# A two-layer attention and mixture-of-experts block on eight cores: weight casts queued in one run, raw loads behind the tokens, channel means first, gates in four products, the second routing in two halves

## The chip, the cores and the metric

One Trainium2 chip, all 8 cores. Each core computes one of the eight images by itself; nothing is exchanged between cores. The metric is the device time of the slowest core in microseconds (us). The profile shows one execution on its slowest core.

## The reference, cut to what matters

Each image is 128 channels by 256 pixels (16 x 16). The four steps below are chained, each behind a normalisation over the channels of a pixel (the one over groups is not used).

```python
x = x + deformable_attention(norm(x))     # 1: 8 heads, 16 sampled positions
t = tokens(x)
t = t + moe0(norm(t))                     # 2: 8 experts of 512 hidden units, best 2 of 8
x = image(t)
x = x + channel_attention(norm(x))        # 3: max d and mean e of each channel
t = t + moe1(norm(t))                     # 4: as 2, the shares by softmax

# 3, of each image, channels c and j
y = d[:, None] * d[None, :] + e[:, None] * e[None, :]
y = softmax(y, axis=-1)
f = alpha * (d @ y) + beta * (e @ y)      # added to every pixel of channel j

# 2 and 4, every expert on every token, weighted by its share (0 where it is not chosen)
logits = t @ gate
for e in range(8):
    out += share[:, e] * (gelu(t @ w1[e] + b1[e]) @ w2[e] + b2[e])
```

## The kernel before

Channels or tokens stand on the 128 partitions. The program for each engine is written out by hand and runs in the order written; semaphores tie the engines together. TensorE is PE, VectorE is DVE, ScalarE is ACT, GpSimd is POOL, and SyncE is SP, which only issues DMAs.

**The products.** Every large product is made in three parts so that it keeps its precision: each operand is split into a rounded high part (float32r) and the rest, and `three` (L446) adds high x high, low x high and high x low. So each weight is needed as a high part `wh` and a low part `wl`.

**The weights.** There are 16 experts in all (8 in each of two layers, numbered 0 to 15 here) of 512 KB. SP loads each as it is into one of `RAW = 6` slots of `raw` (L319), and a slot is loaded again when the low parts of the expert that was in it are done. An expert has two pieces, 2e (first product) and 2e + 1 (second product), 32 pieces in all. High parts of the pieces 0 to 9 are rounded by ACT (L579); those of the experts 5 to 15 come by eleven casting DMAs that POOL issues (L954, `weights_hi` of POOL), straight from the weights in memory. Low parts are differences raw - high: DVE makes the pieces 0, 1, 2, 4 and 5 (L713), POOL the other 27 (L949, `weights_lo` of POOL), in the order `LO_POOL`. How many of them POOL makes at which place is set by tables: `POOL_LO`, `POOL_CASTS` and, within a layer, `POOL_LO_WINDOW` and `POOL_CASTS_WINDOW`.

**The start.** SP loads the tokens `xt_in` (L311), then the first raw expert, then the image `x_c` (L314), then five raw experts. ACT loads the first parameters, and the second part of the parameters (`par`, 249.5 KB, L688) once the tokens are in. PE runs 12 products on an idle tile (`keep_clock`, L339), then transposes the normalised tokens (L345). POOL adds the output bias to the image (`xb`, L983), for which it needs both parts of the parameters. DVE rounds the gates (L772), and PE multiplies keys and values (L380), for which they need the second part.

**A layer of experts.** The 32 slices of hidden units of a layer are 15 units of two slices and two of one. For each unit PE makes the hidden values (`hidden`, L447 to L449), ACT the gelu (L651), ACT or DVE the high part `hh` (L660, L891), DVE the low part `hl` (L893), and PE the second product (`output`). Unit u + 4 of the first product stands ahead of unit u + 1 of the second in PE's order. Six products of each layer are the gates (`logits`, L509 to L514). DVE picks the best two experts (`choose`) and makes the shares `comb` (`share_two` in layer 0, `share_all` in layer 1), which PE spreads over the partitions (L525, L532). `weigh` (L907) multiplies an expert's output by its shares into `prod`; POOL adds the experts 0 to 5 into `acc` (L975), DVE the last two (L922, L926). POOL's stage in a layer starts when the shares are done.

**Between the layers.** PE turns the sum back to tokens (L418 to L425), DVE takes statistics (L720, L722), POOL the root (L959), and then `channels` makes step 3: PE transposes the normalised tokens to channels (L430), takes the mean of each channel by a product (L432), ACT copies the mean (L624), PE turns mean and maximum into rows (L435, L437), ACT multiplies the means (L627), DVE adds the products of the maxima (L810).

Of the kernel before, what the change touches and what calls it, by code (L numbers as in the profile page):

```python
# [14 lines left out]
F32 = mybir.dt.float32  # L15
F32R = mybir.dt.float32r
# [50 lines left out]
LO_POOL = (3, 6, 8, 7, 10, 9, 12, 11, 14, 13, 15) + tuple(range(16, 24)) + (24, 26, 25, 28, 27, 30, 29, 31)  # L67
# [6 lines left out]
POOL_CASTS = dict(softmax=2, norm1=5)  # L74
POOL_LO = dict(softmax=1, acc=1, norm2=2, chexp=1, norm3=2)
POOL_LO_WINDOW = ((3, 2, 2, 2, 2, 0), (3, 2, 2, 2, 0, 0))
POOL_CASTS_WINDOW = ((0, 1, 1, 1, 1, 0), (0, 0, 0, 0, 0, 0))
# [4 lines left out]
ROUTE_AT = [0, 1]  # L82
# [24 lines left out]
def metaformer(nc, x, xt, params, weights_in, out):  # L107
    ctx = ExitStack()
    with ctx:
# [22 lines left out]
        gate_hi = sb("gate_hi", [P, 2, E], F32R)  # L132
        gate_lo = sb("gate_lo", [P, 2, E], F32R)
# [118 lines left out]
        gate_mm, shift_done, ex_done, comb_done = sem("gate_mm"), sem("shift_done"), sem("ex_done"), sem("comb_done")  # L252
# [57 lines left out]
        def _(sp):  # L310
            sp.dma_start(xt_in[:], xt).then_inc(xt_in_done, 16)  # L311
            for e in range(2 * E):
# [20 lines left out]
        def _(pe):  # L333
# [79 lines left out]
            def channels():  # L413
# [14 lines left out]
                for t in range(TT):  # L428
                    pe.wait_ge((xn0_done, xn1_done)[t], 3)
                    transpose(tile(pB, t), xn[:, t], ident).then_inc(xnc_mm, 1)  # L430
                for t in range(TT):
                    mm(pH[0][:, P:P + 1], xn[:, t], per_pixel[:], start=t == 0, stop=t == TT - 1).then_inc(mean_mm, 1)  # L432
# [18 lines left out]
            def experts(n):  # L451
# [53 lines left out]
                def logits():  # L505
# [5 lines left out]
                    for t in range(TT):  # L511
                        last = three(other[:, t * E:(t + 1) * E], tile(xh, t), tile(xl, t), gate_hi[:, n],
                                     gate_lo[:, n], True, True)
# [182 lines left out]
        def _(dve):  # L696
# [34 lines left out]
            def attention():  # L731
# [40 lines left out]
                link(nc.vector.tensor_copy(gate_hi[:], gates))  # L772
                tt(gate_lo[:], gates, gate_hi[:].bitcast(F32), ALU.subtract).then_inc(dve_const, 1)
# [47 lines left out]
            def experts(n):  # L821
# [13 lines left out]
                def choose():  # L835
                    dve.wait_ge(gate_mm, n + 1)
                    link(nc.vector.tensor_copy(flat(logit[:]), other[:, 0:TT * E]))
# [27 lines left out]
                def share_all():  # L865


# [5 lines left out]
                    link(nc.vector.reciprocal(down[:], down[:]))  # L873
# [37 lines left out]
                for k in range(UNITS):  # L911
                    split(k)
                    if k == ROUTE_AT[n]:
                        (share_two, share_all)[n]()
                    if WEIGH_AFTER <= k < UNITS - 2 and (k - WEIGH_AFTER) % 2 == 0:
                        weigh((k - WEIGH_AFTER) // 2)
# [21 lines left out]
        def _(pool):  # L938
# [22 lines left out]
            def experts(n):  # L961

                pool.wait_ge(comb_done, n + 1)
                for e in range(E - 2):
                    weights_hi(POOL_CASTS_WINDOW[n][e])
# [90 lines left out]
```

## Time and profile before

| | |
|---|---|
| time, 3 runs | 90.8, 91.03 (median), 91.93 us |
| the profiled execution: its own time | 91.05 us |
| its span, first to last instruction of the slowest core (core 7) | 89.3 us |
| spans of all cores | 88.4 to 89.3 us |
| busy share of the span: PE, DVE, ACT, POOL | 88%, 69%, 67%, 59% |
| granted TensorE clock, as share of full speed | 0.993 to 1.000 |
| moved by DMA | 15.86 MB |

The profiled execution is 0.02 us above the median of the runs; 1.75 us of it lie outside the span. PE's busy share counts the products on the idle tile too (18.6 us of them), which do no work for the result. A row of the timeline has a start, a length, the engine, the line, the operation and how many are merged, and in brackets how long the engine stood idle before it and what ended that. Lines are those of the kernel before.

### The profile page before, as it was taken

How to read it: one execution, taken by the hardware profiler on the slowest of the kernel's cores; microseconds unless marked ns; L12 is line 12 of the kernel's file. 1: busy time of each engine (PE TensorE's matmuls, PEld its weight loads, DVE VectorE, ACT ScalarE, POOL GpSimd, SP SyncE). 2: the span in 40 equal slices, each digit the busy share in tenths (PEclk: the TensorE clock that was granted, in tenths of full speed). 3: DMA queues.
4: the chain of work that ended last, by engine and by line, in shares of the span. 5: the costliest groups of instructions: out<-in, count | busy, mean ns of one | idle time of the engine just before them, and what ended most of it. 6: DMA issues, size and time to landing. Idle time of an engine off the chain costs nothing.

```text
span 89.3 us, 1691 instructions; the slowest of 8 cores (88.4 to 89.3 us)
## 1 busy us (share of the span) xinstructions
PE 78.4 (88%) x550; PEld 64.0 (72%) x550; DVE 61.6 (69%) x171; ACT 59.7 (67%) x140; POOL 52.4 (59%) x60
## 2 busy tenths in 40 slices
PE   5977976989999999999998498689999899999950
PEld 2314634654799989999997545337998899999940
DVE  1063489857797736579977863556687799998790
ACT  4105697593799999999798012825998985867800
POOL 1030004467705899999999368486007999998300
PEclk9999999999999999999999999999999999999997
DMA  1969999809999999999999960710000092000001
GB/s 15 179 193 320 285 300 329 316 9 255 250 310 297 286 327 310 360 296 307 363 308 272 325 222 2 180 62 0 0 0 2 1 252 112 0 0 0 0 0 59
DMA packets 4920, 15.86 MB, mean 178 GB/s; under 512 B 552, under 2 KB 1200, under 8 KB 4912
## 3 DMA queue, kind: packets, MB, share of 16 engines
q1 hardware_dynamic: 3040, 9.58, 36.6%
q0 software_dynamic: 1584, 5.77, 21.7%
q10 hardware_dynamic: 288, 0.41, 2.1%
q8 instruction: 4, 0.07, 0.3%
q14 instruction: 4, 0.03, 0.2%
HBM read 15.62 MB, written 0.14 MB: 177 GB/s over the span
## 4 chain that ended last, share of the span: by engine, by line
PE 32%; POOL 24%; issue 14%; DVE 11%; ACT 11%; DMA 4%; POOLq 0%; DVEq 0%; ACTq 0%
POOL wl L949 14%; POOL acc L975 5%; DMA xt_in<-in_xt 4%; ACT pH L651 4%; PE pY L447 4%; PE pY L449 4%; PE pY L448 4%; PE pH L447 3%; POOL rstd L959 3%; PE pH L448 3%; PE pH L449 3%; ACT hh L660 2%; DVE xn L729 2%; POOL wh L954 2%; PE pH L479 1%
## 5 line engine op out<-in xcount | busy, mean ns | idle before, releaser
L949 POOL TENSOR_TENSOR wl<-raw,wh 128x512 fp32r<-128x512 f32 x27 | 34.2, 1286 | 13.7 <-DVE comb L881 5.6
L651 ACT ACTIVATE pH<-pH,par 128x256 f32<-128x256 f32 x60 | 24.0, 450 | 4.8 <-PE pH L449 3.2
L893 DVE TENSOR_TENSOR hl<-pH,hh 128x512 fp32r<-128x512 f32 x30 | 20.3, 690 | 6.6 <-ACT hh L660 4.7
L339 PE MATMUL pH<-idle 128*128 128x512 bf16 x64 | 18.6, 427 | 0.9 <-DVE idle L928 0.9
L447 PE MATMUL pY<-hh,wh 128*128 128x256 f32 x64 | 18.5, 289 | 0.6 <-DVE hl L893 0.6
L449 PE MATMUL pY<-hl,wh 128*128 128x256 f32 x64 | 18.0, 281 | 0.0
L448 PE MATMUL pY<-hh,wl 128*128 128x256 f32 x64 | 17.9, 279 | 0.0
L447 PE MATMUL pH<-xh,wh 128*128 128x256 f32 x56 | 16.0, 286 | 0.0
L448 PE MATMUL pH<-xh,wl 128*128 128x256 f32 x56 | 15.8, 283 | 0.0
L449 PE MATMUL pH<-xl,wh 128*128 128x256 f32 x56 | 15.8, 282 | 0.0
L660 ACT ACTIVATE hh<-pH 128x512 fp32r<-128x512 f32 x20 | 12.0, 599 | 1.7
L447 PEld LDWEIGHTS pY<-hh,wh 128*128 128x128 f32 x64 | 12.1, 189 | 1.0 <-POOL wl L949 0.6
L339 PEld LDWEIGHTS pH<-idle 128*128 128x128 bf16 x64 | 6.9, 111 | 7.6 <-issue 2.8
L448 PEld LDWEIGHTS pY<-hh,wl 128*128 128x128 f32 x64 | 12.1, 189 | 0.0
L449 PEld LDWEIGHTS pY<-hl,wh 128*128 128x128 f32 x64 | 12.0, 188 | 0.0
L448 PEld LDWEIGHTS pH<-xh,wl 128*128 128x128 f32 x56 | 10.7, 190 | 0.0
L449 PEld LDWEIGHTS pH<-xl,wh 128*128 128x128 f32 x56 | 10.7, 190 | 0.0
L447 PEld LDWEIGHTS pH<-xh,wh 128*128 128x128 f32 x56 | 10.6, 189 | 0.0
L573 ACT ACTIVATE xn<-xn,rstd 128x128 f32<-128x128 f32 x4 | 1.6, 402 | 10.3 <-POOL rstd L959 10.3
L907 DVE SCALAR_TENSOR_TENSOR prod<-pY,par,cb 128x256 f32<-128x256 f32 x16 | 7.6, 477 | 1.0 <-ACT cb L645 0.9
L959 POOL TENSOR_TENSOR rstd<-mv,half 128x2 f32<-128x2 f32 x4 | 2.9, 713 | 8.8 <-DVE mv L722 8.8
L975 POOL TENSOR_TENSOR acc<-acc,prod 128x256 f32<-128x256 f32 x10 | 7.3, 734 | 1.1 <-DVE prod L907 0.9
(213 smaller groups left out, 118.9 us busy)
## 6 DMA issues: line engine op xcount, KB each, us to landing
raw<-in_weights SPq DMA_DIRECT2D x16, 512.0 KB, 7.9
wh<-in_weights POOLq DMA_DIRECT2D x11, 512.0 KB, 8.8
cb<-comb_rows SPq DMA_DIRECT2D x2, 384.0 KB, 4.5
par<-in_params ACTq DMA_DIRECT2D x1, 249.5 KB, 9.1
par<-in_params ACTq DMA_DIRECT2D x1, 152.0 KB, 3.9
xt_in<-in_xt SPq DMA_DIRECT2D x1, 128.0 KB, 3.7
x_c<-in_x SPq DMA_DIRECT2D x1, 128.0 KB, 6.5
out<-x_moe SPq DMA_DIRECT2D x1, 128.0 KB, 1.7
```

Of the source, the lines that this page charges most:

```text
L339: mm(pH[1][:], idle[:].to_broadcast([P, P]), idle[:].to_broadcast([P, 4 * P]), start=True, stop=True)
L447: mm(bank, hi, mh, start=first, stop=False)
L448: mm(bank, lo, mh, start=False, stop=False)
L449: return mm(bank, hi, ml, start=False, stop=last)
L651: last = fn(one, one, ACT.Gelu, bias=col(f"b1_{n}")[:, t:t + 1])
L660: fn(ring(hh, K), unit_bank(u), ACT.Copy).then_inc(hi_act, 1)
L729: ts(xn[:, 0], src[0], mv[:, 0, 0:1], rstd[:, 0:1], ALU.subtract, ALU.mult).then_inc(xn0_done, 1)
L893: tt(ring(hl, K), unit, ring(hh, K).bitcast(F32), ALU.subtract).then_inc(lo_done, 1)
L907: stt(prod[:, e % 2], pY[e % 2][:, 0:PIX], col(f"b2_{n}")[:, e:e + 1], cb[:, e], ALU.add, ALU.mult)\
L949: tt(w_rows(wl, i), raw_rows(i), w_rows(wh, i).bitcast(F32), ALU.subtract).then_inc(w_lo["pool"], 1)
L959: tt(rstd[:], mv[:, :, 1], half[:], ALU.pow).then_inc(root_done, 1)
L975: tt(acc[:], (resid[n] if e == 0 else acc)[:], prod[:, e % 2], ALU.add).then_inc(acc_done, 1)
```

## The change

1. **Casts.** All eleven casting DMAs of POOL are issued ahead of layer 0: two behind the first low piece as before, nine behind the root of the second normalisation (five before). The table that put four of them between POOL's additions in layer 0 is gone.
2. **Order of low pieces.** POOL makes piece 7 ahead of piece 8.
3. **Raw loads.** SP waits until the tokens `xt_in` have landed before it issues the first raw load; the image and all raw loads stand behind that wait.
4. **Channel means.** In `channels` PE takes the means ahead of the transposes.
5. **Gates.** The gates' high and low parts lie side by side in one tile, so one product by the tokens' high part makes both (16 columns); with the product of the tokens' low part by the gates' high part that is four products instead of six. DVE adds the two parts from PSUM by a reduction where it copied before.
6. **Second routing.** `share_all` of layer 1 is cut in two: the part up to the reciprocal stands behind `split(0)`, the rest behind `split(1)`. Before, all of it stood behind `split(1)`.

```diff
-LO_POOL = (3, 6, 8, 7, 10, 9, 12, 11, 14, 13, 15) + ...
+LO_POOL = (3, 6, 7, 8, 10, 9, 12, 11, 14, 13, 15) + ...
-POOL_CASTS = dict(softmax=2, norm1=5)
+POOL_CASTS = dict(softmax=2, norm1=9)
-POOL_CASTS_WINDOW = ((0, 1, 1, 1, 1, 0), (0, 0, 0, 0, 0, 0))
-ROUTE_AT = [0, 1]
-        gate_hi = sb("gate_hi", [P, 2, E], F32R)
-        gate_lo = sb("gate_lo", [P, 2, E], F32R)
+        gate_parts = sb("gate_parts", [P, 2, 2, E], F32R)
...
             sp.dma_start(xt_in[:], xt).then_inc(xt_in_done, 16)
+            sp.wait_ge(xt_in_done, 16)
             for e in range(2 * E):
...
                 for t in range(TT):
                     pe.wait_ge((xn0_done, xn1_done)[t], 3)
+                    mm(pH[0][:, P:P + 1], xn[:, t], per_pixel[:], start=t == 0, stop=t == TT - 1).then_inc(mean_mm, 1)
+                for t in range(TT):
                     transpose(tile(pB, t), xn[:, t], ident).then_inc(xnc_mm, 1)
-                for t in range(TT):
-                    mm(pH[0][:, P:P + 1], xn[:, t], per_pixel[:], start=t == 0, stop=t == TT - 1).then_inc(mean_mm, 1)
...
                     for t in range(TT):
-                        last = three(other[:, t * E:(t + 1) * E], tile(xh, t), tile(xl, t), gate_hi[:, n],
-                                     gate_lo[:, n], True, True)
+                        mm(other[:, 2 * t * E:2 * (t + 1) * E], tile(xh, t), gate_parts[:, n],
+                           start=True, stop=False, skip_group_check=True)
+                        last = mm(other[:, 2 * t * E:(2 * t + 1) * E], tile(xl, t), gate_parts[:, n, 0],
+                                  start=False, stop=True, skip_group_check=True)
...
-                    link(nc.vector.tensor_copy(flat(logit[:]), other[:, 0:TT * E]))
+                    parts = other[:, 0:2 * TT * E].rearrange("p (t a e) -> p t e a", t=TT, a=2)
+                    link(red(logit[:], parts, AX, ALU.add))
...
                     tt(both[:], is1[:], is2[:], ALU.add)
-                    link(nc.vector.reciprocal(down[:], down[:]))
+                    nc.vector.reciprocal(down[:], down[:]).then_inc(down_done, 1)
+
+                def share_all_ends():
+                    dve.wait_ge(down_done, 1)
                     link(tt(up[:], up[:], down[:], ALU.mult))
...
                     split(k)
-                    if k == ROUTE_AT[n]:
+                    if k == 0:
                         (share_two, share_all)[n]()
+                    if k == 1 and n == 1:
+                        share_all_ends()
...
                 for e in range(E - 2):
-                    weights_hi(POOL_CASTS_WINDOW[n][e])
                     weights_lo(POOL_LO_WINDOW[n][e])
```

The next two lists are POOL's order from the root of the second normalisation to the third addition of layer 0, before and then now (`w_in3` and the like are the landings of raw slots, `w_hi` the pieces that ACT rounded, `w_cast5` the landing of the cast of expert 5; "x5" are five equal rows).

```order
L959 TENSOR_TENSOR rstd<-mv,half 128x2 [waits var_done]
L954 DMA wh<-in_weights 128x1024 x5
L949 TENSOR_TENSOR wl<-raw,wh 128x512 [waits w_hi,w_in3,comb_done]
L949 TENSOR_TENSOR wl<-raw,wh 128x512 [waits w_hi,w_in4]
L949 TENSOR_TENSOR wl<-raw,wh 128x512 [waits w_hi,w_in3]
L975 TENSOR_TENSOR acc<-resid,prod 128x256 [waits resid_done,prod_done]
L954 DMA wh<-in_weights 128x1024
L949 TENSOR_TENSOR wl<-raw,wh 128x512 [waits w_cast5,w_in5]
L949 TENSOR_TENSOR wl<-raw,wh 128x512 [waits w_hi,w_in4]
L975 TENSOR_TENSOR acc<-acc,prod 128x256 [waits acc_done,prod_done]
L954 DMA wh<-in_weights 128x1024
```

```order
L965 TENSOR_TENSOR rstd<-mv,half 128x2 [waits var_done]
L960 DMA wh<-in_weights 128x1024 x9
L955 TENSOR_TENSOR wl<-raw,wh 128x512 [waits w_hi,w_in3,comb_done]
L955 TENSOR_TENSOR wl<-raw,wh 128x512 [waits w_hi,w_in3]
L955 TENSOR_TENSOR wl<-raw,wh 128x512 [waits w_hi,w_in4]
L980 TENSOR_TENSOR acc<-resid,prod 128x256 [waits resid_done,prod_done]
L955 TENSOR_TENSOR wl<-raw,wh 128x512 [waits w_cast5,w_in5]
L955 TENSOR_TENSOR wl<-raw,wh 128x512 [waits w_hi,w_in4]
L980 TENSOR_TENSOR acc<-acc,prod 128x256 [waits acc_done,prod_done]
```

Four casts moved from between the additions to the run ahead of the layer, and the piece of slot 4 changed places with the second of slot 3.

The next two lists are DVE's order in layer 1 from its first low part `hl` to the shares `comb`, before and then now (`is`, `up`, `down`, `both`, `den` are small tiles of the routing).

```order
L893 TENSOR_TENSOR hl<-pH,hh 128x512 [waits hi_act,y_mm,dve_step]
L893 TENSOR_TENSOR hl<-pH,hh 128x512 [waits hi_act,y_mm]
L852 TENSOR_TENSOR is<-par,top_at 128x16
L853 TENSOR_TENSOR is<-par,top_at 128x16
L870 TENSOR_SCALAR up<-ex 128x16 [waits ex_done]
L871 TENSOR_SCALAR down<-ex 128x16
L872 TENSOR_TENSOR both<-is 128x16 [waits dve_step]
L873 RECIPROCAL down<-down 128x16
L874 TENSOR_TENSOR up<-up,down 128x16 [waits dve_step]
...
L881 TENSOR_TENSOR comb<-up,rden 128x16 [waits cb_mm,dve_step]
```

```order
L897 TENSOR_TENSOR hl<-pH,hh 128x512 [waits hi_act,y_mm,dve_step]
L854 TENSOR_TENSOR is<-par,top_at 128x16
L855 TENSOR_TENSOR is<-par,top_at 128x16
L871 TENSOR_SCALAR up<-ex 128x16 [waits ex_done]
L872 TENSOR_SCALAR down<-ex 128x16
L873 TENSOR_TENSOR both<-is 128x16 [waits dve_step]
L874 RECIPROCAL down<-down 128x16
L897 TENSOR_TENSOR hl<-pH,hh 128x512 [waits hi_act,y_mm]
L878 TENSOR_TENSOR up<-up,down 128x16 [waits down_done]
...
L885 TENSOR_TENSOR comb<-up,rden 128x16 [waits cb_mm,dve_step]
```

Six small operations moved from behind the second `hl` to ahead of it; six stay behind it.

## Rows read from the trace of the kernel before

**Rows 1.** Spans of the cores (mean granted clock behind), one of eight.

```profile
core 2: 88.8 us, clock 1.000
```

**Rows 2.** DMA issues: size, us from issue to landing; then landings of all casts.

```profile
par<-in_params ACTq DMA_DIRECT2D x1, 249.5 KB, 9.1
...
xt_in<-in_xt SPq DMA_DIRECT2D x1, 128.0 KB, 3.7
...
DMA to landing us min/median/max: 7.2/8.8/16.0
```

**Rows 3.** Timeline of core 7, the start: PE, POOL and DVE.

```profile
0.93 5.28 PE L339 MATMUL pH<-idle 128*128 128x512 bf16 x12 [0.93 <-DVE idle L928]
...
6.92 0.41 PE L345 MATMUL pH<-par,xn 128*128 128x128 f32 x2 [0.70 <-DVE xn L729]
...
10.19 0.49 DVE L753 SCALAR_TENSOR_TENSOR dist<-th,par 128x128 f32<-128x128 f32 x2 [1.12 <-ACT th L595]
...
13.80 0.90 POOL L983 TENSOR_TENSOR xb<-x_c,par 128x256 f32<-128x256 f32 x1 [7.41 <-DMA par<-in_params]
...
14.15 0.59 DVE L772 CAST gate_hi<-par 128x16 fp32r<-128x16 f32 x1
```

**Rows 4.** Timeline of core 2, the first transposes.

```profile
5.99 0.41 PE L345 MATMUL pH<-par,xn 128*128 128x128 f32 x2 [0.22 <-DVE xn L729]
```

**Rows 5.** Timeline of core 4, the rounding of the gates.

```profile
13.92 0.18 DVE L772 CAST gate_hi<-par 128x16 fp32r<-128x16 f32 x1 [0.48 <-DMA par<-in_params]
```

**Rows 6.** Timeline of core 7, POOL in layer 0.

```profile
21.32 2.69 POOL L954 DMA_DIRECT2D wh<-in_weights  x5
27.07 1.29 POOL L949 TENSOR_TENSOR wl<-raw,wh 128x512 fp32r<-128x512 f32 x1 [3.06 <-DVE comb L863]
29.38 2.52 POOL L949 TENSOR_TENSOR wl<-raw,wh 128x512 fp32r<-128x512 f32 x2 [1.01 <-ACT wh L579]
...
32.54 0.58 POOL L954 DMA_DIRECT2D wh<-in_weights  x1
...
48.54 1.27 POOL L949 TENSOR_TENSOR wl<-raw,wh 128x512 fp32r<-128x512 f32 x1
```

**Rows 7.** Timeline of core 7, DVE at the end of both layers, PE behind the first.

```profile
45.24 0.47 DVE L907 SCALAR_TENSOR_TENSOR prod<-pY,par,cb 128x256 f32<-128x256 f32 x1
...
48.69 1.40 DVE L922 TENSOR_TENSOR acc<-acc,prod 128x256 f32<-128x256 f32 x1 [0.37 <-POOL acc L975]
...
85.63 0.43 DVE L922 TENSOR_TENSOR acc<-acc,prod 128x256 f32<-128x256 f32 x1
...
50.23 0.46 PE L418 MATMUL pA<-par,acc 128*128 128x128 f32 x2 [1.56 <-DVE acc L922]
```

**Rows 8.** Timeline of core 7, PE: first product of unit 6 in layer 0.

```profile
30.85 0.28 PE L447 MATMUL pH<-xh,wh 128*128 128x256 f32 x1
```

**Rows 9.** Timeline of core 7, the channel attention: PE, DVE.

```profile
53.40 0.44 PE L430 MATMUL pB<-par,xn 128*128 128x128 f32 x2
53.67 0.50 PE L432 MATMUL pH<-per_pixel,xn 128*128 128x1 f32 x4
...
55.36 0.35 DVE L810 SCALAR_TENSOR_TENSOR scores_c<-pA,de,mean_part 128x128 f32<-128x128 f32 x1 [1.06 <-ACT mean_part L627]
```

**Rows 10.** Timeline of core 7, layer 1: gates and routing on PE and DVE.

```profile
61.52 0.17 PE L447 MATMUL pA<-gate_hi,xh 128*128 128x8 f32 x1
...
62.11 0.36 PE L447 MATMUL pH<-xh,wh 128*128 128x256 f32 x1
...
65.43 0.17 DVE L852 TENSOR_TENSOR is<-par,top_at 128x16 f32<-128x16 f32 x1
...
66.25 0.18 DVE L874 TENSOR_TENSOR up<-up,down 128x16 f32<-128x16 f32 x1
...
67.16 0.17 DVE L881 TENSOR_TENSOR comb<-up,rden 128x16 f32<-128x16 f32 x1
```

**Rows 11.** Waits in layer 1, longest first: us in total, times, longest.

```profile
PEld pA L532 <- DVE comb L881: 0.2, 1, 0.2
```

More of the change, by code:

```diff
@@ L64 @@
 LO_ON = ["dve" if i in LO_DVE else "pool" for i in range(PIECES)]
-LO_POOL = (3, 6, 8, 7, 10, 9, 12, 11, 14, 13, 15) + tuple(range(16, 24)) + (24, 26, 25, 28, 27, 30, 29, 31)
+LO_POOL = (3, 6, 7, 8, 10, 9, 12, 11, 14, 13, 15) + tuple(range(16, 24)) + (24, 26, 25, 28, 27, 30, 29, 31)
 LO_POOL = tuple(i for i in LO_POOL if LO_ON[i] == "pool")
@@ L251, in metaformer @@
         xT_mm, x_hi, x_lo, resid_done = sem("xT_mm"), sem("x_hi"), sem("x_lo"), sem("resid_done")
-        gate_mm, shift_done, ex_done, comb_done = sem("gate_mm"), sem("shift_done"), sem("ex_done"), sem("comb_done")
+        gate_mm, shift_done, ex_done, down_done, comb_done = (sem("gate_mm"), sem("shift_done"), sem("ex_done"),
+                                                              sem("down_done"), sem("comb_done"))
         cb_mm, cb_sb = sem("cb_mm"), sem("cb_sb")
@@ L771, in attention @@
                 gates = par[:, COL["gate0"][0]:COL["gate1"][1]].rearrange("p (l e) -> p l e", l=2)
-                link(nc.vector.tensor_copy(gate_hi[:], gates))
-                tt(gate_lo[:], gates, gate_hi[:].bitcast(F32), ALU.subtract).then_inc(dve_const, 1)
+                link(nc.vector.tensor_copy(gate_parts[:, :, 0], gates))
+                tt(gate_parts[:, :, 1], gates, gate_parts[:, :, 0].bitcast(F32), ALU.subtract).then_inc(dve_const, 1)
                 dve.wait_ge(kv_mm, 1)
```

## The prediction, made before the changed kernel ran

> **What bounds the kernel now.** I read the page's busy shares first: PE is busy for 88% of the span, but with the products on the idle tile in it, so the share says little. The spans of the cores came next, since the time is that of the slowest: core 7 has 89.3 us, core 2 has 88.8 us [rows 1]. Then the timeline of the start on both cores, and of core 7 from there on, with one question at each stretch: which wait ends last there? Four answers matter.
>
> At the start PE runs twelve products on the idle tile until 6.2 us and its transposes begin at 6.92 us, 0.70 us of idle time before them ended by DVE's normalised tokens [rows 3], because the tokens took 3.7 us to land [rows 2]. On core 2 the transposes begin at 5.99 us [rows 4]. In the layers PE is nearly solid, so only what shortens PE's own stream or a gap in it counts there. Behind layer 0 PE waits 1.56 us for one addition on DVE that takes 1.40 us; the same operation takes 0.43 us behind layer 1 [rows 7]. It began 0.15 us after POOL began a low piece of 1.27 us, and 0.37 us late because POOL's last addition was late [rows 6, 7]. In the channel attention DVE waits 1.06 us for the product of the means [rows 9].
>
> **The change part by part.** The sum is made against the profiled execution's own 91.05 us (span 89.3 us, 1.75 us around it); it stands 0.02 us above the median of the runs.
>
> *Raw loads behind the tokens.* With only the tokens and the first parameters on their way, I expect the tokens to land early enough for PE's idle products to end last, as on core 2: 6.92 - 5.99 = 0.93 us on core 7, nothing on core 2 [rows 3, 4]. From below: the tokens land no earlier, 0. I take 0.9. The raw loads start some 2 us later. What hides that: the first of them is wanted only when ACT is through with the offsets, and the page's slices show the DMA engines at rest between the first six raw loads and the casts, so the lateness does not pile up; without that cover each microsecond of lateness at ACT's first rounding is a microsecond of the chain.
>
> *Parameters earlier.* ACT issues their second part when the tokens are in, so 1 us earlier on core 7, and now with hardly any raw loads queued ahead. They took 9.1 us [rows 2], and two things wait for them. POOL's `xb` began at 13.80 us and held the rounding of the gates on DVE: 0.59 us on core 7, where `xb` ran beside it, against 0.18 us on core 4, where the gates came first [rows 3, 5]. That is 0.41 us ahead of the keys. If the parameters land by 9 us or so, `xb` is gone by then: a gain of 0.41. But `xb` then runs at about 9 us, where the offsets' chain (10.19 us on DVE [rows 3], 9.3 us when shifted by 0.9) stands on both of its sides. By rows a meeting costs 0.41 (the gates) to 0.97 (the addition, 1.40 - 0.43 [rows 7]). So between -0.6 and +0.41; I take +0.2, nearer to the gain, as `xb` needs only 0.9 us [rows 3] and DVE has gaps there.
>
> That row can be weighed against a rule. The Trainium skill (SBUF — State Buffer, Who interferes with whom) says that a DVE operation with two inputs in SBUF and a GpSimd operation that reads SBUF never share: the second to issue waits until the first has ended. The gates' row agrees (0.59 us, ending as `xb` does). By the rule a meeting in the offsets' chain costs up to the whole of `xb`, 0.90 us, and the sum would be 88.3 + 0.2 + 0.9 = 89.4 us; by the gates' row it would be 88.9.
>
> *Casts and piece 7 (POOL, layer 0).* POOL issues five casts in 2.69 us [rows 6], 0.54 us each; four more end at 21.32 + 9 x 0.54 = 26.2 us. It then waited until 27.07 us for the shares, 3.06 us of idle time [rows 6], so the four are hidden with 0.9 us to spare; if that cover is gone, each 0.5 us delays POOL's stage alone. In the stage four casts go (0.58 us each [rows 6], 2.3 us), and so does the 1.01 us in which POOL waited for ACT's rounding of piece 8 [rows 6]: piece 7 was rounded long before. Together 3.3 us less. POOL cannot use all of it: expert 5's addition needs `prod`, which DVE ends at 45.24 + 0.47 = 45.7 us [rows 7]. So that addition ends at about 46.45, and the low piece behind it at 46.45 + 1.27 = 47.7 us, where it began at 48.54 [rows 6]. DVE's addition wants to begin at 48.69 - 0.37 = 48.32 us. It then meets nothing: 0.37 + (1.40 - 0.43) = 1.34 us [rows 7]. PE stands behind it with nothing else to do, so it is on the path. Bounds 0 (POOL still there) and 1.34; I take 1.3.
>
> Casts that are issued early also share the DMA engines with raw loads earlier. The pieces of the casts moved are used in layer 1 only, and raw loads lie many microseconds ahead of POOL, so I cost that at nothing; the price without that cover is in the rivals.
>
> *Channel means.* The mean's products begin at 53.67 us, 0.27 us after the transposes [rows 9], and now take their place. The maximum, which comes from the transposes, is late by about as much, and must end before DVE's product of both; there were 1.06 us of idle time to take it [rows 9]. Bounds 0 and 0.27; I take 0.25.
>
> *Gates.* Six products take 62.11 - 61.52 = 0.59 us [rows 10], 0.1 each whatever the columns, I assume; two fewer are 0.2 us of PE's stream in each layer. In layer 0 ACT is late a few units on, so I take 0.1 of it (0 to 0.2); in layer 1 see below. The reduction in place of a copy is one small operation for another (0.17 us for sixteen columns [rows 10]).
>
> *Second routing.* From the first mark at 65.43 us to the cut at 66.25 us there are 0.82 us [rows 10]. They move into a time in which DVE waits for ACT's second high part, so the shares, done at 67.16 + 0.17 = 67.33 us, come some 0.75 us earlier. PE reached its transposes of the shares 0.2 us before they were done [rows 11]. That 0.2 and the 0.2 of the gates make 0.4 us; more only if something behind also moves. Bounds 0.2 and 0.8, the upper one if the next wait of PE, also behind ACT and DVE, goes as well.
>
> *The sum.* Core 7: 0.9 + 0.2 + 1.3 + 0.25 + 0.1 + 0.4 = 3.15 us, to a span of 86.15. Core 2 has no 0.9 to gain: 88.8 - 2.25 = 86.55 us. It began 0.93 us earlier than core 7 [rows 3, 4] and ended only 0.5 us earlier [rows 1], so it loses 0.4 us later on, which is not touched. The slowest core becomes one like it: 86.55 + 1.75 = 88.3 us.
>
> **The rivals.**
>
> *A. The addition still meets POOL.* If POOL runs more than 0.6 us later than worked out (47.7 against 48.32), the low piece is still there. For it: casts or raw loads that land late in a busier DMA. Against it: POOL waited for no load in the whole stage. Time 88.3 + 1.3 = 89.6 us. Chance 0.14.
>
> *B. The start gives nothing.* The tokens land as late as before and `xb` meets the offsets' chain: on core 7 all of 1.1 us goes and 0.6 is lost, 91.05 - 2.05 + 0.6 = 89.6 us. For it: on core 7 the tokens took 3.7 us [rows 2] although their load was issued first. Against it: nothing else can be in their way now. Chance 0.12.
>
> *C. Casts fill POOL's DMA queue: slower.* Seven casts were issued with none landed, without a longer issue [rows 6]. Eleven may be too many: if the queue holds seven, the last one waits until the fourth has landed, issued at about 21.9 us and landing 8.8 to 16.0 us later [rows 2], at 30.7 to 37.9 us. POOL makes piece 6 only behind that, and PE needs it at 30.85 us for unit 6 [rows 8]; in the middle (34.3 us, 0.6 for the issue left, 1.29 for the piece) PE waits 34.3 + 0.6 + 1.3 - 30.85 = 5.3 us. The 1.3 is lost too: 88.3 + 1.3 + 5.3 = 94.9 us. It is slower than before from a wait of 1.5 us, so from a POOL free later than 31 us. Against it: no sign of any limit in the rows. Chance 0.05.
>
> *D. More than worked out.* The rest of the 0.41, and the second wait in layer 1 as well: 88.3 - 0.2 - 0.4 = 87.7 us, or less if core 2's loss goes too. Chance 0.14.
>
> **How the numbers follow.** The forecast, 88.3 us give or take 0.7, has 0.55. The range for 8 in 10 reaches from 87.0, just below what core 7 would have with every upper bound taken (0.93 + 0.41 + 1.34 + 0.27 + 0.2 + 0.8 = 3.95 us, so 87.1), over D, A and B, to 90.2, where A and half of B's 1.3 come together. Two per cent, about what a measurement of this kernel can tell from no change, is 1.8 us: the line is at 89.2 us. The forecast (nearly all of it) and D lie below: 0.55 x 0.95 + 0.14, and a little of A and B, 0.72. A and B, and C where the wait is short, lie within 2%: 0.23. Slower by more is C with a long wait and what I have not seen: 0.05.
>
> **What would show it.** Right: transposes at about 6.0 us on every core; the gates' rounding at 0.18 us; nine casts in about 4.9 us, over before the shares; the addition behind layer 0 at 0.43 us with no low piece beside it; PE's transposes of the shares without a wait. Wrong: a POOL row of casts much longer than 0.54 us each, a wait of POOL or PE for a load in layer 0, ACT waiting for a raw load before 19 us, `xb` beside the offsets' chain with a longer DVE operation, or a span that still follows the landing of the tokens.

## The result, and the profile after

The changed kernel takes 88.35 us in the median (88.1 to 88.8), the kernel before 91.04 us on the same chip: the ratio is 0.970, 95% interval 0.967 to 0.973. That is faster by more than 2%, and 0.05 us from the forecast of 88.3 us. Not every term behind the forecast came out as worked out, and the sections below say which. One run of gates_back and two of raw0_first, in which some cores were granted a lower clock, are left out of the times below.

Each stretch was read from the timelines of all eight cores, start to start, of one profiled execution. "First product" is the start of the first product of layer 0 (L478, before L479), "layer 0" runs from there to the start of `x_moe`, "to scores" from there to `scores_c`, "the end" from `xl` of layer 1 to the end of the span. From `scores_c` to that `xl` it was 5.33 us in both kernels.

| median of the eight cores, us | before | after | gain |
|---|---|---|---|
| first product, median (latest core) | 22.30 (22.77) | 21.64 (22.07) | 0.66 (0.70) |
| layer 0 | 27.82 | 26.42 | 1.40 |
| to scores | 4.77 | 4.51 | 0.26 |
| the end | 28.57 | 28.29 | 0.28 |

The latest first product and the slowest span belong to core 7 before and to core 1 after: 89.3 us became 86.5 us. The spans of three cores in the changed kernel, as in [rows 1]:

```profile
core 1: 86.5 us, clock 1.000
core 2: 86.0 us, clock 1.000
...
core 7: 86.3 us, clock 0.997
```

**The start.** Core 7's timeline, to be held against [rows 3]: its transposes moved from 6.92 to 6.14 us, the distances from 10.19 to 9.41, and the rounding of the gates takes 0.17 us, because `xb` is over by 11.84 us.

```profile
6.14 0.41 PE L344 MATMUL pH<-par,xn 128*128 128x128 f32 x2 [0.98 <-DVE xn L730]
9.41 0.49 DVE L754 SCALAR_TENSOR_TENSOR dist<-th,par 128x128 f32<-128x128 f32 x2 [1.12 <-ACT th L596]
...
11.23 0.61 POOL L988 TENSOR_TENSOR xb<-x_c,par 128x256 f32<-128x256 f32 x1 [5.62 <-DMA x_c<-in_x]
...
13.50 0.17 DVE L773 CAST gate_parts<-par 128x16 fp32r<-128x16 f32 x1
```

The page's list of DMA issues (of core 1) answers to [rows 2]: the second part of the parameters lands 7.3 us after its issue in place of 9.1, the tokens after 2.8 in place of 3.7. Those of [rows 2] are of core 7, so the ranges over all cores say more: parameters 4.7 to 7.3 us in place of 9.0 to 10.2, tokens 2.6 to 3.0 in place of 2.7 to 3.7.

```profile
par<-in_params ACTq DMA_DIRECT2D x1, 249.5 KB, 7.3
...
xt_in<-in_xt SPq DMA_DIRECT2D x1, 128.0 KB, 2.8
```

There is a wait that the kernel before did not have. On cores 1, 3 and 5 ACT waits 0.5 to 0.7 us for raw expert 1, and cores 1 and 3 are the slowest (86.5 us) although their transposes began at 6.03 us, earlier than core 7's. The timeline of ACT on core 3:

```profile
13.82 1.15 ACT L580 ACTIVATE wh<-raw 128x512 fp32r<-128x512 f32 x2 [0.73 <-DMA raw<-in_weights]
```

And `xb` does meet the offsets' chain where its data are early. DVE and POOL on core 2:

```profile
9.04 0.61 POOL L988 TENSOR_TENSOR xb<-x_c,par 128x256 f32<-128x256 f32 x1 [3.73 <-DMA x_c<-in_x]
9.12 0.88 DVE L754 SCALAR_TENSOR_TENSOR dist<-th,par 128x128 f32<-128x128 f32 x2 [1.12 <-ACT th L596]
```

The same distances took 0.49 us on core 7 above. With the wait and the meetings, the time from the transposes to the first product is between 15.43 us (core 6) and 16.04 us (core 1).

**Layer 0.** POOL on core 1, to be held against [rows 6]. Nine casts go in one row, 0.53 us each, and are over 0.93 us before the shares; the wait of 1.01 us for ACT is gone; the last addition starts when `prod` is there, not when POOL is free.

```profile
20.62 4.80 POOL L960 DMA_DIRECT2D wh<-in_weights  x9
26.35 3.78 POOL L955 TENSOR_TENSOR wl<-raw,wh 128x512 fp32r<-128x512 f32 x3 [0.93 <-DVE comb L865]
...
44.98 0.74 POOL L980 TENSOR_TENSOR acc<-acc,prod 128x256 f32<-128x256 f32 x1 [0.42 <-DVE prod L911]
45.67 1.29 POOL L955 TENSOR_TENSOR wl<-raw,wh 128x512 fp32r<-128x512 f32 x1
```

The low piece ends at 46.96 us; DVE's addition comes 0.46 us later and takes 0.42 us, as behind layer 1. DVE on the same core, then PE, which waited 1.56 us here before [rows 7] and has no idle time in its row now:

```profile
47.42 0.42 DVE L928 TENSOR_TENSOR acc<-acc,prod 128x256 f32<-128x256 f32 x1
```

```profile
47.99 0.46 PE L417 MATMUL pA<-par,acc 128*128 128x128 f32 x2
```

**Channel attention and layer 1.** On core 7 DVE's wait ahead of `scores_c` fell from 1.06 us [rows 9] to 0.47, and what ends it is no longer ACT's scaled mean but PE's product of the maximum. The last operation of the shares of layer 1 starts 5.65 us behind `xl` in place of 6.47, and the wait of PE for them [rows 11] is not in the list of waits any more.

```profile
52.64 0.35 DVE L811 SCALAR_TENSOR_TENSOR scores_c<-pA,de,mean_part 128x128 f32<-128x128 f32 x1 [0.47 <-PE pA L436]
```

### The profile page after: what moved, and what is told of

Its sections match the earlier page's. It is cut to its first block, busy times and chain, and to the rows that moved or that the text cites. A ratio compares the mean times of both kernels' runs of the same rounds, so it can differ in the third digit from the quotient of the medians.

```text
span 86.5 us, 1683 instructions; the slowest of 8 cores (85.8 to 86.5 us)
## 1 busy us (share of the span) xinstructions
PE 78.2 (90%) x546; PEld 63.8 (74%) x546; DVE 60.4 (70%) x171; ACT 60.0 (69%) x140; POOL 52.0 (60%) x60
## 4 chain that ended last, share of the span: by engine, by line
PE 59%; DMA 14%; DVE 10%; ACT 6%; issue 3%; POOL 3%; SPq 1%; DVEq 0%; POOLq 0%
DMA raw<-in_weights 11%; PE pY L446 8%; PE pY L447 7%; PE pY L448 7%; PE pH L446 7%; PE pH L447 7%; PE pH L448 7%; DMA xt_in<-in_xt 3%; PE pH L338 3%; DVE hl L897 2%; POOL rstd L965 2%; PE pB L526 2%; ACT L568 1%; POOL wl L955 1%; PE pH L478 1%
## 5 line engine op out<-in xcount | busy, mean ns | idle before, releaser
L895 DVE CAST hh<-pH 128x512 fp32r<-128x512 f32 x10 | 6.9, 686 | 0.7 <-ACT pH L652 0.6
```

The source lines that it names most:

```text
L895: nc.vector.tensor_copy(ring(hh, K), unit).then_inc(hi_dve, 1)
```

## The experiments

Twelve more kernels ran, the changed one again and eleven variants of it, beside runs of the kernel before on the same chip (90.8 to 91.1 us). Their stretches, read as above:

| kernel | us | ratio to before, 95% interval | first product, median (latest) | layer 0 | to scores | the end |
|---|---|---|---|---|---|---|
| changed, first run | 88.35 | 0.970 (0.967 to 0.973) | 21.64 (22.07) | 26.42 | 4.51 | 28.29 |
| after_again | 88.28 | 0.968 (0.964 to 0.973) | 21.68 (21.99) | 26.42 | 4.52 | 28.28 |
| casts_back | 89.10 | 0.981 (0.978 to 0.983) | 21.60 (21.98) | 27.12 | 4.63 | 28.28 |
| order_back | 88.26 | 0.973 (0.971 to 0.976) | 21.70 (21.89) | 26.42 | 4.51 | 28.34 |
| piece_late | 88.95 | 0.979 (0.977 to 0.982) | 21.61 (21.79) | 27.07 | 4.63 | 28.37 |
| no_hold | 89.07 | 0.983 (0.980 to 0.986) | 22.06 (22.54) | 26.42 | 4.51 | 28.27 |
| means_back | 88.43 | 0.970 (0.966 to 0.975) | 21.59 (21.80) | 26.42 | 4.66 | 28.31 |
| gates_back | 88.44 | 0.970 (0.966 to 0.975) | 21.67 (21.91) | 26.52 | 4.52 | 28.34 |
| route_back | 88.60 | 0.971 (0.967 to 0.976) | 21.60 (21.99) | 26.42 | 4.52 | 28.55 |
| image_third | 88.42 | 0.974 (0.971 to 0.976) | 21.80 (22.18) | 26.42 | 4.52 | 28.28 |
| raw0_first | 88.78 | 0.976 (0.973 to 0.980) | 21.66 (22.48) | 26.42 | 4.52 | 28.29 |
| xb_later | 88.24 | 0.971 (0.969 to 0.974) | 21.50 (21.71) | 26.42 | 4.52 | 28.36 |
| xb_image | 88.56 | 0.974 (0.971 to 0.977) | 21.61 (22.18) | 26.43 | 4.52 | 28.26 |

The first product of one core differs by up to 0.6 us from run to run of the changed kernel; layer 0 and the way to the scores repeat within 0.04 us on all eight cores. So the stretches decide where the times can't. For casts_back, piece_late and no_hold the interval holds 0.98, so whether they are faster than the kernel before by 2% stays unclear; all others are.

**The theory** on trial is the prediction's: the start was held up by the raw loads beside the tokens, the addition behind layer 0 was held up by POOL's low piece beside it, and that piece was late because of the casts and of piece 8. The rivals stand with each run.

### Casts back between the additions

```diff
-POOL_CASTS = dict(softmax=2, norm1=9)
+POOL_CASTS = dict(softmax=2, norm1=5)
+POOL_CASTS_WINDOW = ((0, 1, 1, 1, 1, 0), (0, 0, 0, 0, 0, 0))
...
+                    weights_hi(POOL_CASTS_WINDOW[n][e])
```

> Changed kernel, but the last four casts of layer 0's hidden pieces stand between POOL's additions again; the order of the low pieces stays new. Theory (the casts' place is what took POOL out of the last addition): POOL again waits about 1.0 us for ACT ahead of the low pieces, its last low piece starts about 1 us later and meets the addition L928, which takes 0.9 to 1.4 us in place of 0.42; time 88.8 to 89.3. Rival (only the order of the low pieces counts, the casts' place is free): L928 0.4, time 88.35 within 0.2.

Measured: 89.10 us. Of the 1.30 us that layer 0 gained beside the gates (below), 0.70 are gone, and 0.12 us of the way to the scores too. The addition takes 1.27 us. But POOL's wait for ACT did not come back, though the theory had said it would: the low pieces stayed in their new order, and the row of three behind the shares has no gap (25.53 us, 3.78 long). POOL was late by its four casts alone, 0.57 us each. POOL, then DVE, on core 1:

```profile
25.53 3.78 POOL L956 TENSOR_TENSOR wl<-raw,wh 128x512 fp32r<-128x512 f32 x3 [3.04 <-DVE comb L866]
...
34.07 0.57 POOL L961 DMA_DIRECT2D wh<-in_weights  x1
...
46.30 1.28 POOL L956 TENSOR_TENSOR wl<-raw,wh 128x512 fp32r<-128x512 f32 x1
```

```profile
46.60 1.27 DVE L929 TENSOR_TENSOR acc<-acc,prod 128x256 f32<-128x256 f32 x1
```

### Piece 8 first again, casts ahead

```diff
-LO_POOL = (3, 6, 7, 8, 10, ...
+LO_POOL = (3, 6, 8, 7, 10, ...
```

> Changed kernel with all nine casts ahead, but the low piece that needs the later ACT piece first again. Theory (POOL has slack ahead of its additions once the casts are gone): the wait of about 1.0 us ahead of the low pieces comes back, the additions still wait for the products, time 88.35 within 0.2. Rival (the order was needed as well): the last low piece ends 1 us later, about 48.0, and reaches into the addition at 47.4, time 88.8 or more.

Measured: 88.26 us, layer 0 the same to 0.01 us. POOL's wait of 1.02 us for ACT is back, and it eats the waits of POOL's additions for the products, which shrink from 1.3 us (0.22, 0.63 and 0.42 on core 1) to 0.27. So of the two edits the casts' place is the one that carries the gain: with the casts ahead the order of the pieces is worth nothing. With the casts in the additions it is worth 0.6 us, the difference of layer 0 between casts_back and the kernel before (27.82 - 27.12), less 0.10 for the gates.

```profile
28.00 2.53 POOL L955 TENSOR_TENSOR wl<-raw,wh 128x512 fp32r<-128x512 f32 x2 [1.02 <-ACT wh L580]
...
44.30 0.74 POOL L980 TENSOR_TENSOR acc<-acc,prod 128x256 f32<-128x256 f32 x1 [0.27 <-DVE prod L911]
```

### The last low piece held beside the addition on purpose

```diff
+            pool.wait_ge(lo_done, UNITS)
             weights_lo(POOL_LO["acc"])
```

> Changed kernel, but POOL holds its last low piece until the last product of layer 0 is there, so that it runs beside the addition L928 on purpose; nothing of the chain of additions is touched. Theory (the addition itself is slowed by a POOL operation that runs beside it): L928 1.2 to 1.4 us in place of 0.42, time 89.1 to 89.4. Rival (the addition was late only because POOL's own addition was late): L928 0.42, time 88.35 within 0.2.

Measured: 88.95 us, layer 0 0.65 us longer, the way to the scores 0.12 us longer. POOL's own additions ran as in the changed kernel (the last one 22.91 us behind the first product of layer 0 in both, 44.25 - 21.34 and 44.98 - 22.07), so the rival falls. POOL, then DVE, on core 1:

```profile
44.25 0.74 POOL L980 TENSOR_TENSOR acc<-acc,prod 128x256 f32<-128x256 f32 x1 [0.41 <-DVE prod L911]
46.35 1.28 POOL L955 TENSOR_TENSOR wl<-raw,wh 128x512 fp32r<-128x512 f32 x1 [1.36 <-DVE hl L897]
```

```profile
46.70 1.21 DVE L928 TENSOR_TENSOR acc<-acc,prod 128x256 f32<-128x256 f32 x1
```

The addition ends at 47.91 us, 0.28 us after the low piece (46.35 + 1.28 = 47.63). In casts_back it ends 0.29 us after it (47.87 and 47.58), and in the kernel before 0.28 us after it (50.09 and 49.81, [rows 6, 7]). So it doesn't run slower beside POOL; it gets done only behind it. This is the rule that the prediction weighed: the Trainium skill (SBUF — State Buffer, Who interferes with whom) says that the two engines take turns on a shared pair of ports and that the second to issue blocks for the whole of the first. The three rows agree but for 0.14 us: alone the addition takes 0.42 us, and it ends 0.28 us behind the piece. The time stayed just below the 89.1 to 89.4 us expected: the addition grew by 0.79 us (1.21 - 0.42), and 0.65 of it reached `x_moe`.

### No wait of SyncE for the tokens

```diff
-            sp.wait_ge(xt_in_done, 16)
```

> Changed kernel without SyncE's wait for the tokens ahead of the raw loads of layer 0, so that these stand beside the tokens in the queues again, as before the change. Theory (the hold is what brought the start forward): tokens land at up to 3.7 us, second parameters at about 9, gates cast L773 0.5 to 0.6 us, the slowest core 0.8 to 1.1 us later, time 89.2 to 89.4, and ACT's wait for raw expert 1 is gone. Rival (the wait of 0.5 to 0.7 us for raw expert 1 that the hold brought on cores 1, 3 and 5 takes the gain back): time 88.6 or less.

Measured: 89.07 us. The parameters land 8.6 to 9.9 us after their issue again, the gates' rounding takes 0.58 us on five cores, ACT waits for no raw load, and the latest first product is at 22.54 us, 0.5 us later than with the wait. The stretches behind it are unchanged. So the hold is worth 0.5 us on the slowest core and 0.7 us of the time (0.8 against order_back on the same chip); the new wait for raw expert 1 doesn't take that back. It fell a little short of what was expected: tokens land up to 3.5 us after their issue, not 3.7. Core 4, PE, then POOL and DVE:

```profile
6.69 0.41 PE L343 MATMUL pH<-par,xn 128*128 128x128 f32 x2 [1.44 <-DVE xn L729]
...
13.34 1.13 POOL L987 TENSOR_TENSOR xb<-x_c,par 128x256 f32<-128x256 f32 x1 [7.18 <-DMA par<-in_params]
...
13.92 0.58 DVE L772 CAST gate_parts<-par 128x16 fp32r<-128x16 f32 x1
```

### The changed kernel again

> The changed kernel as it is, beside the three that follow, so that effects of a few tenths of a microsecond are read on one chip. Both theories: 88.35 within 0.3, and the same stretches as in its first profile: x_moe to scores_c 4.5 us, xl of layer 1 to the end of the span 28.2 us.

Measured: 88.28 us, with the same stretches.

### Channel means behind the transposes again

```diff
-                    mm(pH[0][:, P:P + 1], xn[:, t], per_pixel[:], ...).then_inc(mean_mm, 1)
-                for t in range(TT):
                     ...
+                for t in range(TT):
+                    mm(pH[0][:, P:P + 1], xn[:, t], per_pixel[:], ...).then_inc(mean_mm, 1)
```

> Changed kernel with the channel means behind the transposes of the channel stage again. Theory (ACT's scaled mean is then late for scores_c by what it was before): the end of x_moe to scores_c is 4.75 to 4.8 us in place of 4.51, time 0.27 above the changed kernel. Rival (the maximum has become the bound, so the means' place is free): 4.51 us and no change of time.

Measured: 4.66 us from `x_moe` to `scores_c`, 0.14 us more than with the means first, and not 0.27; the time is 0.15 us above after_again. Both theories miss. The wait is ACT's again, 1.06 us as in [rows 9]; core 7:

```profile
52.66 0.35 DVE L811 SCALAR_TENSOR_TENSOR scores_c<-pA,de,mean_part 128x128 f32<-128x128 f32 x1 [1.06 <-ACT mean_part L628]
```

With the means first the mean itself came only 0.17 us earlier (ACT's wait for it behind the normalised tokens fell from 0.82 to 0.65 us), and the transposes behind them began 0.46 us later, not 0.27, so that DVE waited 0.97 us for them in place of 0.53. The changed kernel's PE on core 7:

```profile
50.83 0.60 PE L429 MATMUL pH<-per_pixel,xn 128*128 128x1 f32 x4
51.29 0.42 PE L431 MATMUL pB<-par,xn 128*128 128x128 f32 x2
```

The other 0.12 us are those that casts_back and piece_late lost in this stretch: where the addition is late, PE's transposes of it come late, and DVE's statistics behind `x_moe` wait for them. So the means are worth 0.14 us and the addition 1.30 + 0.12.

### Six gate products and a copy again

```diff
-                        mm(other[:, 2 * t * E:2 * (t + 1) * E], tile(xh, t), gate_parts[:, n], ...)
-                        last = mm(other[:, 2 * t * E:(2 * t + 1) * E], tile(xl, t), gate_parts[:, n, 0], ...)
+                        last = three(other[:, t * E:(t + 1) * E], tile(xh, t), tile(xl, t),
+                                     gate_parts[:, n, 0], gate_parts[:, n, 1], True, True)
...
-                    link(red(logit[:], parts, AX, ALU.add))
+                    link(nc.vector.tensor_copy(flat(logit[:]), other[:, 0:TT * E]))
```

> Changed kernel with six gate products and a copy in place of four products and a reduction, in both layers; the routing of layer 1 stays in two halves. Theory (the gain of 0.43 us behind xl of layer 1 comes from both parts): the stretch from xl of layer 1 to the end is 0.15 to 0.3 us longer, layer 0 0 to 0.1 us longer, time 0.15 to 0.4 above the changed kernel. Rival 1 (the routing carries it all): no change in the stretch. Rival 2 (the gates carry it all): 0.4 to 0.5 longer.

Measured: 88.44 us, 0.16 above after_again; layer 0 0.10 us longer, the end 0.05 us longer by the medians, less than the theory's 0.15. The end holds the last transfer; read up to the last product of DVE in layer 1 it is cleaner: on core 7 this comes 25.41 us behind `xl` in the kernel before, 25.13 in the changed one and 25.21 with the gates back. So the gates are worth 0.08 us in layer 1, though PE's stream is shorter by the 0.22 us forecast (on core 7 the hidden product behind the gates starts 0.37 us after the first gate product, 0.59 us before, [rows 10]).

### Second routing in one piece again

```diff
-                    if k == 0:
+                    if k == n:
                         (share_two, share_all)[n]()
```

> Changed kernel with the whole second routing behind the second piece of layer 1 again, gates as in the changed kernel. Theory (both parts share the gain): the stretch from xl of layer 1 to the end is 0.15 to 0.3 us longer, comb of layer 1 about 0.9 us later, time 0.15 to 0.3 above the changed kernel. Rival 1 (the routing carries it all): 0.4 to 0.5 longer. Rival 2 (the products wait for something else than the shares): comb later, the stretch unchanged.

Measured: 88.60 us, 0.32 above after_again; the last operation of the shares 0.82 us later, the end 0.27 us longer, the last product 25.41 us behind `xl`, as in the kernel before. PE waits 0.3 us for the shares again (waits of the weight loads on core 7):

```profile
PEld pA L533 <- DVE comb L885: 0.3, 1, 0.3
```

So the whole 0.28 us hangs on the routing: with it in one piece the gates' 0.08 us are lost in front of the same wait. What the two expectations called a gain of 0.43 us set the end of core 7 before against that of core 1 after, with spans rounded to 0.1 us; the medians, and core 7 alone (28.57 and 28.29), give 0.28. The first rival of the routing, 0.4 to 0.5, rested on that figure; in kind it is what happened.

### Four edits at the start

`image_third` loads `x_c` behind raw expert 1, `raw0_first` issues raw expert 0 ahead of SyncE's wait, `xb_later` holds POOL's `xb` until DVE's `smp` is done, `xb_image` does the first and the third:

```diff
 image_third, xb_image
-                if e == 1:
+                if e == 2:
 raw0_first
-            sp.wait_ge(xt_in_done, 16)
...
+                if e == 1:
+                    sp.wait_ge(xt_in_done, 16)
 xb_later, xb_image
+            pool.wait_ge(smp_done, 1)
```

> Changed kernel with the image x_c loaded behind raw expert 1 in place of ahead of it. Theory (raw 1 is late because x_c stands ahead of it, 0.5 to 0.7 us of ACT's wait on the late cores): that wait is gone on all cores or under 0.2, the first product of layer 0 starts at 21.7 or earlier on the latest core in place of 22.0, time 88.0 (87.8 to 88.2). xb runs later and DVE's L754 takes 0.49 on all cores. Rival (the wait is set by the hold of SyncE, not by what stands between): the wait stays at 0.5, time 88.3.

Measured: the wait for raw 1 is gone on all cores, and raw 1 lands at 12.6 us at the latest in place of 13.95, which fits `x_c` ahead of it as the cause. And yet the latest first product is at 22.18 us, the time 88.42: the 88.0 us of the theory missed. `x_c` lands later, and `xb` has come to lie beside the rounding of the gates: 0.58 us on cores 0, 5 and 7. One meeting was traded for another. Core 5:

```profile
13.12 0.99 POOL L988 TENSOR_TENSOR xb<-x_c,par 128x256 f32<-128x256 f32 x1 [7.57 <-DMA x_c<-in_x]
```

```profile
13.56 0.58 DVE L773 CAST gate_parts<-par 128x16 fp32r<-128x16 f32 x1
```

> Changed kernel with the load of raw expert 0 issued ahead of SyncE's wait for the tokens, all others behind it. Theory (the raw loads, not the parameters, made the tokens late): tokens land up to 0.5 us later, at 3.2 to 3.6, ACT's wait for raw 1 is gone, and the two cancel: 88.3 within 0.25. Rival (one load is too little to delay the tokens): first product at 21.6 on the latest core, time 87.9.

Measured: 88.78 us, worse than either expected. ACT's wait for raw 1 is gone, as expected. But one raw load is enough to hold the tokens up: they land up to 3.5 us after their issue (core 5, transposes at 6.71 us), and `xb` still meets the distances (0.95 us on core 0).

> Changed kernel with POOL's xb held until the offsets' softmax has been read, so that it can't run beside DVE's distances L754. Theory (POOL's xb makes L754 0.51 to 0.88 us on the cores where x_c lands early): L754 0.49 on all cores, the first product up to 0.3 us earlier on cores 0, 2, 4 and 6; the time unchanged within 0.2, since the latest cores wait for raw expert 1 and not for this. Rival (the even cores set the time as often): 88.0 to 88.1. If L754 stays above 0.6 on the even cores, the meeting isn't its cause.

Measured: the distances take 0.49 us on all cores, and the latest first product is the earliest of all runs, 21.71 us. They were 0.49 in after_again too, where `xb` ran ahead of them or behind them, so this run alone doesn't show the cause. The first run does: on cores 0, 2, 4 and 6 `xb` ran beside them, and the first of the two distances took 0.31 to 0.68 us in place of 0.29 and ended 0.14 to 0.15 us behind `xb`. Nor are the distances the only place: on core 5 of after_again `xb` met `smp` (0.88 us, in place of 0.43). On cores 0, 2, 4 and 6 the first product moved by -0.11, 0, +0.09 and +0.38 us against the first run, so no gain there can be told from the scatter. Nor can the time, 88.24 us with a ratio of 0.971, be told from the changed kernel's. ACT still waited 0.31 and 0.22 us for raw 1 on cores 1 and 5, whose first products came at 21.61 and 21.35 us: a wait that short is absorbed. DVE on core 5 of after_again, then POOL and DVE on core 0 of xb_later:

```profile
10.83 0.88 DVE L762 TENSOR_TENSOR smp<-dist 128x256 f32<-128x256 f32 x1
```

```profile
9.20 0.49 DVE L754 SCALAR_TENSOR_TENSOR dist<-th,par 128x128 f32<-128x128 f32 x2 [1.12 <-ACT th L596]
...
10.65 0.43 DVE L762 TENSOR_TENSOR smp<-dist 128x256 f32<-128x256 f32 x1
...
11.25 0.96 POOL L989 TENSOR_TENSOR xb<-x_c,par 128x256 f32<-128x256 f32 x1 [5.85 <-DVE smp L762]
```

> Both edits, xb held and x_c behind raw expert 1. Theory: first product at 21.6 or earlier on the latest core, time 87.9 (87.7 to 88.1), the same as with x_c alone behind raw 1 within 0.15, as that already moves xb away. Rival (the held xb comes to lie beside the layer's first casts or low pieces and delays these): later than 88.1.

Measured: 88.56 us; the latest first product at 22.18 us. With `x_c` late, `xb` runs beside the gates' rounding on cores 3, 5 and 6 (0.58 us), held or not, so the time expected, 87.9 us, missed again. None of the four is a version that can be shown to beat the changed kernel.

## Why the prediction came out, and which of its steps did not

- **Tokens (0.9 on core 7, nothing on core 2).** Transposes went from 6.92 to 6.14 us on core 7 (0.78) and from 5.99 to 5.84 on core 2; over all cores they begin at 5.76 to 6.14 us, for 6.0 forecast. no_hold shows that the hold of SyncE does it, and raw0_first that a single raw load beside the tokens undoes part of it.
- **Parameters and `xb` (+0.2, between -0.6 and +0.41).** The gates' rounding takes 0.17 us on every core, so the 0.41 us came where there were any to gain; the meeting in the offsets' chain came as well where `x_c` was early (0.39 us on core 2). The step had `xb` waiting for the parameters; it now waits for the image, which the same hold makes later (`xb` starts behind `x_c` at 8.7 to 11.7 us). And the 0.90 us that it gave `xb` is not what `xb` needs: alone it takes 0.61, and the row of [rows 3] was itself held up by a low part of DVE. The rule weighed there was that for two inputs; the rounding of the gates has one (see the last section). With the transposes, core 7's first product is 1.07 us earlier, for 1.1 forecast.
- **Raw loads late, at no cost.** This step failed, and by two signs that the prediction itself had named: ACT waiting for a raw load before 19 us, and `xb` beside the offsets' chain. The cover, ACT busy with the offsets until the first raw load is there, holds for raw 0 but for 0.11 us on core 1; raw 1 is late for ACT by 0.52, 0.57 and 0.73 us on cores 5, 1 and 3. What that costs shows behind the gates. From their rounding to the first product it is 8.20 to 8.23 us on 84 of the 104 cores of the changed kernel and its variants, those where `xb` is out of the gates' way and ACT waits for raw 1 by 0.31 us or less; 8.62 or 8.63 us on the twelve where `xb` is in their way; and 8.31, 8.53 and 8.65 us on cores 5, 1 and 3 (the other five, with waits of 0.33 to 0.70 us, lie from 8.21 to 8.55). So the wait costs 0.1 to 0.45 us, and 0.33 us on core 1, the slowest.
- **Casts and piece 7 (1.3, at most 1.34).** 1.30 us in layer 0 and 0.12 behind it, so 1.42: right in its place and slightly more than its upper bound, which left out that PE's late transposes hold up the statistics. The casts carry it; the edit of the piece, costed together with them, is worth nothing beside them. That the casts' loads would cost nothing held: on core 1 they landed up to 29.9 us after their issue (16.0 before, [rows 2]), and no engine waited for one.
- **Channel means (0.25).** The stretch gained 0.26, but only 0.14 of it by the means; the rest belongs to the addition. The step failed in two sizes: the mean came 0.17 us earlier and not 0.27, and the transposes, with them the maximum, came 0.46 us later and not "about as much", so that PE's product of the maximum became what ends DVE's wait (0.47 us). That the sum of the stretch is right is luck.
- **Gates (0.1 in layer 0) and layer 1 (0.4, at least 0.2).** 0.10, and 0.28. The 0.2 us of PE's wait for the shares came (0.20), the gates' part was mis-sized: 0.08 in place of 0.2. PE's stream did get 0.22 us shorter, but on core 7 DVE's first `hl` ends 3.36 us behind `xl` with four gate products or six, and PE's products with it start only 0.14 us earlier at first and 0.08 us from the second on.
- **Which core is the slowest.** The forecast took one like core 2 and left it 0.4 us "which is not touched". That step failed too. Core 2's loss before was a late transfer of the shares' rows: 6.4 us to landing where core 7 has 4.5, and DVE's third product of layer 1 waited 1.46 us (the row puts it down to PE, which had long been done); its last product came 25.89 us behind `xl`, 25.4 us on the others. In the changed kernel core 2's rows landed after 4.2 us and its span is 86.0 us, 0.5 us below the 86.55 worked out for it; why they were late before stays open. The slowest is core 1. It had begun like core 2 before (transposes at 6.04 us), and the forecast's own terms would take it from 88.5 to 86.3 us; it is at 86.5, because its first product came no earlier (22.02 us before, 22.07 after). Against core 6 it lost 0.33 us by the wait for raw 1, and 0.27 us ahead of the gates (rounded 7.50 us after the transposes, 7.23 on core 6), where `xb` met a low part of DVE (0.95 us in place of 0.69). So the span of 86.55 us came out by luck: one miss took 0.5 us off the core that it was worked out for, and another put some 0.25 us on the core that took its place.

The rows of the kernel before for that last point, DVE on core 2, then its DMA issues from 60 us on:

```profile
74.86 0.48 DVE L907 SCALAR_TENSOR_TENSOR prod<-pY,par,cb 128x256 f32<-128x256 f32 x1 [1.46 <-PE pY L449]
```

```profile
cb<-comb_rows SPq DMA_DIRECT2D x2, 384.0 KB, 6.4
```

Of the rivals, A did not happen (casts_back and piece_late show what it would have cost: 0.8 us, not 1.3), B did not (no_hold is near it, 89.07 us), and C has nothing for it: nine casts in a row took 0.53 us each, and on core 1 all eleven were issued by 24.8 us, before the first landed at 27.2. D did not happen either: core 2's loss went, but the wait for raw 1 came in its place.

## What to carry to other kernels

Where two engines share a way into memory, the price of an instruction depends on what the other engine started just before; so an early, fixed place for the work that can go early (here the casts) can be worth more than a reordering of the work that must be late (1.30 us against 0.60 here). A transfer that is held back for the sake of another one moves everything queued behind it: list who waits for each of those, on the slowest core and not only on the one in the profile. And measure the parts of a change by stretches, on all cores: the time here came within 0.05 us of the forecast while the core that the sum was made for missed by 0.5 us and another took its place.

## What the runs showed of the hardware that was not expected

The meeting of POOL and DVE isn't limited to operations with two inputs in memory. DVE's rounding of the gates, with one input, took 0.58 us in place of 0.17, and on core 6 of after_again an operation with one tensor and two constants (L761, minimum and subtraction) took 0.58 in place of 0.36, each beside `xb`. The Trainium skill (SBUF — State Buffer, Who interferes with whom) counts cast and tensor_scalar among the operations that can take the shared pair; the two rows agree. DVE's `hl`, which takes one of its two inputs from PSUM, kept its 0.69 us beside POOL's low pieces. It works both ways: `xb` took 0.96 us in place of 0.61 where DVE's low part L714 had begun ahead of it (core 0 of xb_later). And the price is nearly one number: in all 94 meetings of the fourteen profiles that made a DVE operation longer by more than 0.08 us, from the rounding of 0.17 us to a low part of 0.69, it ended by its own length less 0.13 to 0.15 us behind POOL's operation. So a meeting costs what is left of the other engine's operation, less 0.14 us. Core 6 of after_again, DVE, then POOL:

```profile
10.59 0.58 DVE L761 TENSOR_SCALAR dist<-dist 128x384 f32<-128x384 f32 x1
```

```profile
10.15 0.80 POOL L988 TENSOR_TENSOR xb<-x_c,par 128x256 f32<-128x256 f32 x1 [4.84 <-DMA x_c<-in_x]
```
